# Spreading GpSimd's scatters, gathers and small operations over the gaps between masks, with gathering one turn ahead of combining

**Trace summary.** The page is one execution under the profiler, slowest core; times in us unless marked ns, Lnnn a source line. Parts: engine busy times, 40 slices in busy tenths (PEclk is TensorE's granted clock), DMA queues, the critical chain, the costliest instruction groups (busy, mean ns, idle before and its releaser), DMA issues. The chain is left out here.

```text
span 1665.4 us, 31030 instructions
## 1 busy us (share of the span) xinstructions
PE 1371.1 (82%) x9378; PEld 994.9 (60%) x9441; DVE 1192.8 (72%) x2853; ACT 810.6 (49%) x1510; POOL 568.7 (34%) x925
## 2 busy tenths in 40 slices
PE   3899999998988888459995488888889369989897
PEld 2677677676766666337773366666666246555564
DVE  4788888777787778368884476667667177877775
ACT  1566676665554555247774154455445233333331
POOL 5000001145566666534333455565554200000000
PEclk9999999999999999679998799999999679999999
DMA  5333421112211221134443212122210300000000
GB/s 195 101 108 94 127 89 48 46 46 52 55 45 47 57 51 43 34 108 142 142 145 113 63 46 57 37 58 54 54 44 23 113 21 1 19 19 20 19 25 13
DMA packets 113921, 107.16 MB, mean 64 GB/s; under 512 B 21328, under 2 KB 93328, under 8 KB 113552
## 3 DMA queue, kind: packets, MB, share of 16 engines
q1 hardware_dynamic: 105600, 89.89, 19.6%
q0 software_dynamic: 4672, 11.54, 2.3%
q10 hardware_dynamic: 3536, 4.34, 0.8%
HBM read 47.40 MB, written 37.36 MB: 51 GB/s over the span
## 5 line engine op out<-in xcount | busy, mean ns | idle before, releaser
L922 DVE TENSOR_REDUCE ab_neg_max<-ab_ps_max 128x2 f32<-128x512 f32 (+1 forms) x448 | 298.7, 685 | 95.1 <-PE ab_ps_max L657 57.8
L829 ACT ACTIVATE ab_probs<-ab_ps_exp 128x512 f32<-128x512 f32 (+1 forms) x512 | 271.6, 543 | 143.3 <-PE ab_ps_exp L637 71.9
L657 PE MATMUL ab_ps_max<-k_blocks,ab_q_stack 128*128 128x512 f32 x448 | 219.9, 494 | 20.1 <-DMA k_blocks<-ab_k_stack 16.0
L639 PE MATMUL ab_ps_exp<-ab_q_shift,k_blocks 128*128 128x256 f32 x768 | 208.4, 327 | 1.1 <-ACT ab_probs L829 0.8
L922 DVE TENSOR_REDUCE c_neg_max<-c_ps_max 128x2 f32<-128x512 f32 (+1 forms) x192 | 127.6, 686 | 77.4 <-PE c_ps_max L662 54.7
L829 ACT ACTIVATE c_probs<-c_ps_exp 128x384 f32<-128x384 f32 x256 | 121.6, 490 | 83.2 <-PE c_ps_exp L637 80.6
L639 PEld LDWEIGHTS ab_ps_exp<-ab_q_shift,k_blocks 128*128 128x128 f32 x768 | 148.2, 196 | 16.7 <-issue 3.8
L1524 ACT ACTIVATE e_hidden<-e_ps_h 128x512 f32<-128x512 f32 (+1 forms) x104 | 62.1, 597 | 196.5 <-PE e_ps_h L1414 196.4
L657 PEld LDWEIGHTS ab_ps_max<-k_blocks,ab_q_stack 128*128 128x128 f32 x448 | 89.1, 200 | 59.8 <-DVE ab_neg_max L922 33.4
L1391 POOL TENSOR_TENSOR e_rstd<-e_var_eps,e_neg_half 128x4 f32<-128x4 f32 x8 | 8.1, 1010 | 332.0 <-DVE e_var_eps L1601 332.0
L1442 PE MATMUL e_ps_y<-e_scaled,e_w_out 128*128 128x512 f32 (+1 forms) x208 | 106.5, 595 | 8.4 <-ACT e_y_t L1550 8.4
(11 more groups left out here) (330 smaller groups left out, 3500.3 us busy)
## 6 DMA issues: line engine op xcount, KB each, us to landing
routing_slots_x<-ab_zeros SPq DMA_DIRECT2D x64, 284.0 KB, 3.2
e_w_raw<-in_r_weights SPq DMA_DIRECT2D x23, 514.5 KB, 4.1
k_blocks<-ab_k_stack SPq DMA_DIRECT2D x64, 128.0 KB, 2.5
k_blocks<-c_k_stack SPq DMA_DIRECT2D x64, 128.0 KB, 2.6
e_x_in<-routing_slots_x SPq DMA_DIRECT2D x23, 256.0 KB, 2.6
routing_slots_y<-e_y_rows SPq DMA_DIRECT2D x23, 256.0 KB, 2.0
k_blocks<-ab_k_stack SPq DMA_DIRECT2D x128, 32.0 KB, 2.0
after_stage<-ab_y_out SPq DMA_DIRECT2D x32, 128.0 KB
```

What stands on the lines that cost most here:

```text
L639: ins = pe.matmul(bank[:, kt * S:kt * S + S], keys, m.q_shift[:, b.r, G, :], start=(kt == 0), stop=True, skip_group_check=True)
L657: ins = pe.matmul(bank, queries, blocks, start=True, stop=not causal, skip_group_check=True)
L829: act.activation(m.probs[:, h % (2 * WG), 0:b.layer.EW], ps_exp[:, h % 2, 0:b.layer.EW], ACT.Exp, scale=SCALE).then_inc(exp_done, 1)
L922: dve.tensor_reduce(m.neg_max[:, qt, GH * G + heads.start:GH * G + heads.stop], ps_max[:, n % 2, :].rearrange("p (h k) -> p h k", h=nh), A ...
```

**Old kernel.**

| what | before |
|---|---|
| median of three runs | 1663.69 us |
| the profiled execution, time and span | 1667.06 us, 1665.4 us |
| window 340 to 690 us (second layer): TensorE, VectorE, ScalarE, GpSimd busy | 303.7, 264.6, 185.1, 208.6 of 350 us |
| window 960 to 1240 us (third layer): the same | 233.5, 191.7, 139.6, 160.7 of 280 us |
| granted TensorE clock in either window | 0.94 |
| one turn of the second layer, from a scatter at 499.50 to the one at 523.00 us | 23.5 us |
| one turn of the third layer, from a `c_rstd_in` at 1083.66 to the one at 1105.68 us | 22.0 us |

**Reference program.**

```python
x = _layernorm(x + _L0_attn_ref(x, ...))          # first attention, 16 heads of 4
x = _layernorm(x + _L0_ffn_ref(x, ...))           # holds the second attention and 8 experts, top 2
x = _layernorm(x + _L1_attn_ref(x, ...))          # third attention, causal, 16 heads of 8
x = _layernorm(x + _L1_ffn_ref(x, ...))           # 16 experts and a shared one

# inside _L0_ffn_ref
nx = _layernorm(x, ln1_w, ln1_b)
x = x + _causal_attention(nx, Wqkv, bqkv, Wo, bo)
nx2 = _layernorm(x, ln2_w, ln2_b)
topk_vals, topk_idx = jax.lax.top_k(nx2 @ gate_W, 2)
gate_w = jax.nn.softmax(topk_vals, axis=-1)       # two experts and two weights for a row
return x + moe_out                                # sum over the two experts of weight * expert(row)
```

**Modification.** In the second layer the four scatters of a batch go one by one: the first behind the mask of slot 15, the others behind the masks of slots 3, 5 and 7 of the next turn (`rt3`), for which GpSimd runs one turn more. The second of two operations on the normed input moves from slot 11 to slot 13. In the third layer the four gathers stand behind the masks of slots 3, 5, 7 and 11, the sum of the two inputs behind that of slot 1, the residual behind that of slot 15; combining goes to the next turn (`mixing_of`), slot 7 instead of 8, so `lag` is 2 there and the stage has one turn more. `first`, the number of turns ahead of the loop, goes from 7 to 10 in the third layer's stage.

```diff
--- before.py
+++ after.py
@@ -290,7 +290,9 @@
               "turn_out": 6, "divide": 6, "stack_k": 8, "copy_k": 8,
               "project_v": 7, "copy_v": 7}
 
-ROUTE = {"stats": 1, "norm": 3, "turn": 15, "logits": 0, "rank": 1, "place": 8, "index": 9, "send": 11}
+ROUTE = {"stats": 1, "norm": 3, "turn": 15, "logits": 0, "rank": 1, "place": 8, "index": 9, "send": (15, 3, 5, 7)}
+
+POOL_C = {"more": 1, "gather": (3, 5, 7, 11), "rstd": 9, "residual": 15}
 
 SLOTS_FULL = {**SLOTS_NORM, "turn_max": 1, "shift": 1, "turn_x": 1, "copy_x": 1}
 
@@ -308,12 +310,13 @@
 
 def attention_stage(nc, tag, k_blocks, layers, clear_blocks, rt):
 
-    lag = 1 if any(layer.norm_in or layer.combine for layer in layers) else 0
+    lag = 2 if any(layer.combine for layer in layers) else 1 if any(layer.norm_in for layer in layers) else 0
     route, combine = any(layer.route for layer in layers), any(layer.combine for layer in layers)
     batches = B * len(layers)
     total = batches + 3 + lag
     drained = total + 2 if route else total
-    first = 10 if any(layer.route for layer in layers) else 7
+    sent = total + 3 if route else total
+    first = 10 if any(layer.route or layer.combine for layer in layers) else 7
     NL = len(layers)
     CONSTANTS = 2 + any(layer.HD < D for layer in layers)
     CLEARED = 2 if clear_blocks else 1
@@ -515,39 +518,40 @@
                 pool.affine_select(blocks, blocks, pattern=[[0, 2], [0, 2], [1, P]], compare_op=ALU.is_ge, fill=0.0, base=0,
                                    channel_multiplier=-1).then_inc(masked, 1)
 
-            def gather(t, tile):
+            def add_more(t):
 
                 b, at = t.local(), t.r
-                if tile == 0:
-                    if positive(count := b.counted(1, 1 - RING)):
-                        if positive(sent := b.counted(1, -RING)):
-                            pool.wait_ge(carried, sent)
-                        pool.wait_ge(mixed, count)
-                        pool.tensor_tensor(m.carry_route[:], m.neg_half[:], m.neg_half[:], ALU.add).then_inc(carried, 1)
-                    pool.wait_ge(x_loaded[at], t.used(48))
-                    x = m.x_in[:, at]
-                    pool.tensor_tensor(x, x, m.more[:, at], ALU.add).then_inc(more_added, 1)
-                for k in range(2):
-                    index = m.route_in[:, at, 4 + 2 * tile + k:5 + 2 * tile + k].bitcast(U32)
-                    pool.indirect_dma_start(m.gathered[:, at, tile, k, :], None, rt.slots_y, bass.IndirectOffsetOnAxis(ap=index, axis=0)).then_inc(gathered[at], 16)
-
-            def scatter(t, tile):
+                if positive(count := b.counted(1, 1 - RING)):
+                    if positive(sent := b.counted(1, -RING)):
+                        pool.wait_ge(carried, sent)
+                    pool.wait_ge(mixed, count)
+                    pool.tensor_tensor(m.carry_route[:], m.neg_half[:], m.neg_half[:], ALU.add).then_inc(carried, 1)
+                pool.wait_ge(x_loaded[at], t.used(48))
+                x = m.x_in[:, at]
+                pool.tensor_tensor(x, x, m.more[:, at], ALU.add).then_inc(more_added, 1)
+
+            def gather(t, n):
+
+                tile, k = divmod(n, 2)
+                index = m.route_in[:, t.r, 4 + n:5 + n].bitcast(U32)
+                pool.indirect_dma_start(m.gathered[:, t.r, tile, k, :], None, rt.slots_y, bass.IndirectOffsetOnAxis(ap=index, axis=0)).then_inc(gathered[t.r], 16)
+
+            def scatter(t, n):
 
                 b = t.local()
-                if tile == 0:
+                if n == 0:
                     if positive(count := b.counted(1, 0)):
                         pool.wait_ge(carried, count)
                     pool.wait_ge(indexed, b.counted(1, 1))
                     pool.tensor_tensor(m.carry_route[:], m.neg_half[:], m.neg_half[:], ALU.add).then_inc(carried, 1)
                     if b.i is None and b.c == 0:
                         pool.wait_ge(zeroed, 16 * PIECES)
-                for k in range(2):
-                    index = m.route_row[:, b.r, 4 + 2 * tile + k:5 + 2 * tile + k].bitcast(U32)
-                    pool.indirect_dma_start(rt.slots_x, bass.IndirectOffsetOnAxis(ap=index, axis=0), m.rows[:, b.r, tile, :], None).then_inc(scattered[b.r], 16)
+                index = m.route_row[:, b.r, 4 + n:5 + n].bitcast(U32)
+                pool.indirect_dma_start(rt.slots_x, bass.IndirectOffsetOnAxis(ap=index, axis=0), m.rows[:, b.r, n // 2, :], None).then_inc(scattered[b.r], 16)
 
             def step(t):
                 mx, ex, tail = t.back(1 + lag), t.back(2 + lag), t.back(3 + lag)
-                rt1, rt2 = t.back(4 + lag), t.back(5 + lag)
+                rt1, rt2, rt3, mixing_of = t.back(4 + lag), t.back(5 + lag), t.back(6 + lag), t.back(lag - 1)
                 if t.opens() and t.n > 0:
                     pool.wait_ge(loaded[t.n], LOADED[t.n])
                 if t.i is None and t.c == 2:
@@ -567,14 +571,18 @@
                         pool.wait_ge(in_normed, t.local().counted(NT, NT))
                         xn = m.x_norm[:, t.r]
                         pool.tensor_tensor(xn, xn, t.layer.wide[:, 1:2, :].to_broadcast([P, NT, D]), ALU.mult).then_inc(in_scaled, 1)
+                    if t.there() and t.layer.norm_in and s == t.at("in_norm") + 2:
+                        xn = m.x_norm[:, t.r]
                         pool.wait_ge(in_scaled, t.local().counted(1, 1))
                         pool.tensor_tensor(xn, xn, t.layer.wide[:, 2:3, :].to_broadcast([P, NT, D]), ALU.add).then_inc(in_ready, 1)
-                    if t.there() and t.layer.combine and s in (0, 2):
-                        gather(t, s // 2)
-                    if t.there() and t.layer.combine and s == 9:
-                        pool.wait_ge(in_eps, t.local().counted(1, 1))
+                    if t.there() and t.layer.combine and s == POOL_C["more"]:
+                        add_more(t)
+                    if t.there() and t.layer.combine and s in POOL_C["gather"]:
+                        gather(t, POOL_C["gather"].index(s))
+                    if mixing_of.there() and mixing_of.layer.combine and s == POOL_C["rstd"]:
+                        pool.wait_ge(in_eps, mixing_of.local().counted(1, 1))
                         pool.tensor_tensor(m.rstd_in[:], m.var_eps_in[:], m.neg_half[:], ALU.pow).then_inc(in_rstd, 1)
-                    if mx.there() and mx.layer.combine and s == 6:
+                    if mx.there() and mx.layer.combine and s == POOL_C["residual"]:
                         pool.wait_ge(in_normed, mx.local().counted(NT, NT))
                         if positive(count := mx.counted(1, 1 - RING)):
                             pool.wait_ge(summed, count)
@@ -582,8 +590,10 @@
                     if rt1.there() and rt1.layer.route and s == ROUTE["stats"] + 1:
                         pool.wait_ge(rt_eps, rt1.local().counted(1, 1))
                         pool.tensor_tensor(m.rstd_rt[:], m.var_eps_rt[:], m.neg_half[:], ALU.pow).then_inc(rt_rstd, 1)
-                    if rt2.there() and rt2.layer.route and s in (ROUTE["send"], ROUTE["send"] + 2):
-                        scatter(rt2, (s - ROUTE["send"]) // 2)
+                    if rt2.there() and rt2.layer.route and s == ROUTE["send"][0]:
+                        scatter(rt2, 0)
+                    if rt3.there() and rt3.layer.route and s in ROUTE["send"][1:]:
+                        scatter(rt3, ROUTE["send"].index(s))
                     if s == tail.at("add_bias") and not tail.layer.combine:
                         res = m.x_res[:, tail.r]
                         pool.wait_ge(res_loaded[tail.r], tail.used(16))
@@ -592,7 +602,7 @@
                         pool.wait_ge(eps_done, tail.local().counted(1, 1))
                         pool.tensor_tensor(m.rstd[:], m.var_eps[:], m.neg_half[:], ALU.pow).then_inc(rstd_done, 1)
 
-            run_layers(pool, step, first, layers, drained)
+            run_layers(pool, step, first, layers, sent)
 
 
         @block.tensor
@@ -1033,7 +1043,7 @@
 
             def step(t):
                 prep, mx, ex, tail = t.back(lag), t.back(1 + lag), t.back(2 + lag), t.back(3 + lag)
-                rt1, rt2 = t.back(4 + lag), t.back(5 + lag)
+                rt1, rt2, mixing_of = t.back(4 + lag), t.back(5 + lag), t.back(lag - 1)
                 if t.opens() and t.n > 0:
                     dve.wait_ge(loaded[t.n], LOADED[t.n])
                     dve.wait_ge(v_cleared[t.n], 2)
@@ -1051,14 +1061,14 @@
                                 dve.wait_ge(xt_done, count)
                         norm(t.local(), m.x_in[:, t.r], m.x_norm[:, t.r], m.stats_in, m.mean_var_in, m.var_eps_in, m.rstd_in,
                              (in_stats, in_aggr, in_eps, in_rstd, in_normed), 0 if s == t.at("in_stats") else 1)
-                    if t.there() and t.layer.combine and s == 8:
-                        mix(t)
```

(10 more changed lines are left out.)

**Outcome.** The kernel now needs 3.7% less time.

The kernel after takes 1602.52 us (median of four runs, 1601.83 to 1602.84) against 1664.29 us before in the same job: a ratio of 0.963, with a 95% interval of 0.961 to 0.965, or 61.8 us less. The profiled execution's span went from 1665.4 to 1601.0 us.

What follows compares the result with a forecast made beforehand. It took TensorE to set the pace in both causal layers, standing still once a turn for GpSimd's mask. 1663.7 - 57 (70% of 81 us of waits) + 2 (additional turn) = 1609 us, range 1590 to 1636.

Steps and rivals of the forecast that it cites:

- That two transfers in a row ahead of a mask end TensorE's wait: Both causal layers: two gathers or scatters of 0.97 and 0.99 us each make the mask TensorE wants 2 to 3 us late.
- That a single transfer behind a mask holds up no weighing by much: Both causal layers: one transfer behind each mask holds a mask up by some 1.3 us at most, several slots before weighing.
- That of the 81 us of waiting for masks in the 32 turns of both layers 30% would be eaten: Third layer 42 us, second 39 us of mask waits; 70%, 57 us, expected, as query wait and exponential-mask-weigh chain remain.
- That a wait costs what it lasts: Both causal layers: waits priced at their length alone, 2.6 x 16 = 42 us and 2.4 x 16 = 39 us.
- That the additional turn costs 2 us: Head of the third layer: the additional turn holds only gathers and mixing, without a full turn; charged 2 us.
- What running one turn ahead is for: Third layer: the additional turn at its head was charged as a 2 us cost, with no gain given.
- The way to the other side: Exponentials, not transfers, end the mask's wait; turns keep their length, additional turn costs 22.0 us: 1686 us; chance of slower 0.05.

**Why the prediction was right, and which of its steps were not.**

The main cause: once in a turn of the two causal layers TensorE stood still for 2.4 to 2.8 us, because two gathers or two scatters in a row, each some 1.0 us on GpSimd with up to 0.3 us around it, stood ahead of the mask that it needed next. With one transfer behind each mask that wait fell from 34.3 us in a stretch of 280 us to 0.2 us in 250 us in the third layer, and from 29.1 us in 280 us to 5.2 us in 260 us in the second, and the kernel went from 1664.3 to 1602.5 us. The scatters' places alone carry 25.9 us of it: with the scatters put back in pairs the kernel took 1628.4 us. The third layer carries the rest, and with its gathers (and the sum ahead of them) back in their old slots, though still one turn ahead of combining, the kernel took 1650.0 us, with the wait back at 3.3 us each. For the third layer, spreading was not enough by itself: the gathers also had to run a turn ahead of combining, as told below.

The prediction gave 1609 us, with a range of 1590 to 1636. Point by point:

- *That two transfers in a row ahead of a mask end TensorE's wait, and that GpSimd has room to spread them:* right, by the two runs just told.
- *That a single transfer behind a mask holds up no weighing by much:* right in the steady turns of both layers (0.2 us left in the third, none between 400 and 640 us in the second). In the second layer's last turns, as the pipeline drains, masks are late by single transfers too: 5.2 us in 4 waits after 640 us.
- *That of the 81 us of waiting for masks in the 32 turns of both layers 30% would be eaten, by the wait for the stacked queries and by the chain from exponential to mask to weighing:* this step failed in its reasons, though its sum came out near. The wait for the queries did stay (10.2 us in 250 us, 9.3 in 280 us before), but as it was there before it eats nothing, and the chain left no wait worth the name in the steady turns. What stands in its place are new waits of TensorE for VectorE: 13.9 us for the maxima in the third layer's stretch (0.8 us before), 9.0 us for the low parts of queries and keys in the second's (1.3 us before).
- *That a wait costs what it lasts:* this step failed. Behind ten of the twelve long waits in the third layer's stretch TensorE ran for some 4 us at about half its clock, 1.2 instead of 2.4 GHz; the granted clock of both layers was 0.94, and is 0.99 to 1.00 now. With multiplications by zeros in the waits of the kernel before, and 3.0 us passing at such a wait where it was 2.8, the kernel took 1643.7 us instead of 1665.7, at a clock of 1.00: 22.0 us were the clock's alone. The Trainium skill, in "TensorE: Matmul & The Clock Gate", section "What's actually happening", says that the clock is full or half, by how busy TensorE has lately been; the stretches of 2 us at 0.52 and 0.63 behind a wait of 2.8 us agree. The same page's section "HAM oscillation — how this bites in real kernels" tells of a wait in each tile that makes each next tile start at half the clock, as the waits in most of these turns did; the waits there last 3 to 5 us, and here 2.7 to 2.9 us were enough. That leaves, by difference and if the two prices add up, about 40 of the 62 us for the waiting, net of the new waits; TensorE's idle time over the whole span fell by 37.6 us. That the sum agreed is luck: a refund that was left out met new waits that were left out too.
- *That the additional turn costs 2 us, as gathers and mixing follow each other without a full turn:* right in size. From the first load of the experts' stage ahead of it to the first combining it was 201.1 us (719.6 to 920.7) and is 201.4 us (691.3 to 892.7), with the added turn in it; from the first combining to the first weighing of the third layer it was 44.1 us (920.7 to 964.8) and is 44.9 us (892.7 to 937.6), and from the last combining to the last stage's first load 76.7 us (1242.9 to 1319.6) and is 78.3 us (1177.5 to 1255.8): 2.7 us in all. What in them made the difference was not looked into by a run.
- *What running one turn ahead is for:* the prediction charged it as a cost and gave it no gain. The third layer needed it. With the gathers spread behind masks but combined in the same turn, the kernel took 1633.9 us: TensorE's wait for masks was gone, but VectorE stood still for the last gather to land, and TensorE for VectorE behind it. With the same late slots and one turn ahead it took 1609.1 us, so that the 24.9 us between them are the landing, with the waits and the lower clock (0.96 against 1.00) behind it. In the third layer neither the spreading nor the turn ahead is worth much alone: against 398.9 us before, measured from the first combining to the last stage's first load, running ahead alone gave 410.8 us and spreading alone 392.5 us, in the later slots; both together gave 368.3 us in those slots and 363.1 us in the slots of the change.
- *The way to the other side, that the exponentials end the wait and the additional turn is paid in full:* it did not come; the masks were late by the transfers.

What stays open: the waits for VectorE that are left were not taken away in a run, so that it isn't shown that they and not something behind them now set the pace. That the third layer has ten turns ahead of its loop instead of seven was not varied by itself; the run with the gathers back in pairs had the ten as well and lost the layer's whole gain, so they are not what it gained from.

**What to carry to other kernels.**

On an engine that works in program order, the place of a transfer decides which consumer pays for it: put each one behind the instruction that another engine waits for, one at a time, and look whether its result still lands in time where it is used; if not, issue it a turn earlier. When TensorE is the engine that waits, look at its granted clock behind the wait before you price it: here the clock was worth 22 us on top of 40. A run that fills the wait with work on zeros separates the two prices without moving anything, if the filling is shorter than the wait.

**What the runs showed of the hardware that was not expected.**

A pause of 2.8 us in an otherwise busy TensorE was followed by some 4 us at about half the clock, though not behind each pause. In the kernel before, ten of the twelve pauses of 2.7 to 2.9 us between 960 and 1240 us were followed by stretches of 2 us at 0.50 to 0.71, and eight of the nine pauses of 2.2 to 2.6 us between 400 and 640 us by stretches at 0.50 to 0.66. In the kernel after, pauses of up to 1.1 us in each turn between 940 and 1190 us were followed by none. Multiplying zeros by zeros kept the granted clock of both layers at 1.00, so that here an otherwise useless 2.4 us of matmuls in each of 25 turns made the kernel before 22.0 us faster.
